# Edge and node stages of a graph network in one loop over node tiles

### Which function is being tuned?

```python
# layer 0: edge MLP (64 -> 256 -> 256), sum over the edges of a node, node MLP
sl = jnp.arange(n)                                        # self loops with zero attributes
e = jax.nn.relu(ea @ ee_w1 + ee_b1) @ ee_w2 + ee_b2
agg = jax.ops.segment_sum(x[src] + e, dst, num_segments=n)
h = (1.0 + eps) * x + agg
h = jax.nn.relu(_ln(h @ w1 + b1, g1, be1))                # 256 -> 1024
h = jax.nn.relu(_ln(h @ w2 + b2, g2, be2))                # 1024 -> 1024
y = h @ w3 + b3                                           # 1024 -> 256
x = _layernorm(x + jax.nn.relu(_ln(x + y, bn_g, bn_b)))
# layer 1: graph attention, 4 heads of 64
Wh = (x @ W.T).reshape(n, 4, 64)
e = leaky_relu(e_src + e_dst, 0.2)                        # att . Wh[src], att . Wh[dst]
alpha = segment softmax of e over dst
x = _layernorm(x + jax.nn.elu(segment_sum(alpha * Wh[src], dst)))
```

### What was edited?

- At the start, x plus the edge MLP's output bias is split into two fp32r terms that add up to it (ScalarE rounds the high one, VectorE subtracts), and both are stored to DRAM side by side: the rows that are gathered are 512 elements long instead of 256.
- The separate edge stage is gone. In one loop over the node tiles every engine first runs an inner loop over the node tile's blocks of four edge tiles (two pairs), then one step of the node pipeline. Sums stay in one PSUM bank over all blocks of a node tile; VectorE no longer adds them to SBUF. The number of blocks is read from the plan, four tiles to a block instead of two to a pair.
- The hidden rows are split the same way (ScalarE the high term, VectorE the low one), and the 0/1 matrix is fp32r, so each edge tile has four fp32r products of 256 columns where it had two f32 ones. VectorE makes the 0/1 matrices of a pair in one instruction.
- Index lists and edge attributes come in blocks of four tiles into eight slots; GpSimd gathers five blocks ahead of the sums. SyncE relays "block landed" as one semaphore.
- The node pipeline is recut to the three PSUM banks fewer that it has: the 1024-wide products and transposes go by halves, square roots are taken on ScalarE and reciprocals on VectorE instead of powers on GpSimd, and the attention scores are eight more columns of the Wh product.

The core of the diff (the functions of the old edge stage, which it deletes whole, stand above):

```diff
+BATCHES = NODE_TILES // BATCH
 UNIT = 2
-AHEAD = 4
+BLOCK = 4
+SLOTS = 8
+LOOK = 5
+START = 8
+SPLIT_HID = True
...
+class Pairs:
...
+    def __init__(self, eng, plan, name):
+        self.eng, self.plan = eng, plan
+        self.reg, self.left = eng.alloc_register(f"{name}_pairs"), eng.alloc_register(f"{name}_blocks")
+        eng.reg_mov(self.reg, START)
+    def loop(self, i):
+        self.eng.reg_load(self.left, self.plan[0:1, COUNT_ROW[BLOCK], bass.ds(i, 1)])
+        return self.eng.Fori(0, self.eng.snap(self.left, min_val=1, max_val=EDGE_TILES))
+    def begin(self, ahead):
+        base = self.eng.snap(self.reg, min_val=START, max_val=MANY)
+        self.at = {k: base if k == 0 else self.eng.snap(base + k) for k in ahead}
+    def done(self, sem, q):
+        self.eng.wait_ge(sem, self.at[q + 1])
+    def end(self):
+        self.eng.reg_add(self.reg, self.reg, UNIT)
...
+        x_parts = nc.dram_tensor("x_parts", (NODE_TILES * P, 2 * D), F32, kind="Internal").ap()
...
+                for b in range(BATCHES):
+                    act.wait_ge(x_added, b + 1)
+                    if b >= 2:
+                        act.wait_ge(high_out[b % 2], 16 * (b // 2))
+                        act.wait_ge(low_made, b - 1)
+                    nc.scalar.activation(x_high[b % 2][:, :], x_all[:, b, :], ACT.Copy).then_inc(high_made, 1)
...
+                for b in range(BATCHES):
+                    sp.wait_ge(high_made, b + 1)
+                    sp.dma_start(batch_rows(x_parts, b)[:, :, 0:D],
+                                 x_high[b % 2][:, :].bitcast(F32).rearrange("p (t d) -> p t d", d=D)).then_inc(
+                                     high_out[b % 2], 16)
+                    sp.wait_ge(low_made, b + 1)
+                    sp.dma_start(batch_rows(x_parts, b)[:, :, D:2 * D],
+                                 x_low[b % 2][:, :].bitcast(F32).rearrange("p (t d) -> p t d", d=D)).then_inc(low_out[b % 2], 16)
...
+                for b in range(BATCHES):
+                    pool.wait_ge(x_in[b], 16)
+                    part = x_all[:, b, :].rearrange("p (t d) -> p t d", d=D)
+                    g.tensor_tensor(part, part, ee_b2_all[:, :].rearrange("p (o d) -> p o d", o=1).to_broadcast(
+                        [P, BATCH, D]), ALU.add).then_inc(x_added, 1)
...
+                    v.tensor_tensor(x_low[c % 2][:, :], x_all[:, c, :], x_high[c % 2][:, :].bitcast(F32),
+                                    ALU.subtract).then_inc(low_made, 1)
...
                 v.tensor_tensor(ee_whb[low, :], ee_b1_raw[low, :], ee_whb[low, :].bitcast(F32), ALU.subtract)
-                v.tensor_scalar(self_row[:, 0:EMB], self_row[:, 0:EMB], 0.0, None, ALU.max)
...
+                v.memset(ones_r[:, :].bitcast(F32), 1.0)
+                chain.step(v.memset(self_parts[:, :].bitcast(F32), 0.0))
+                high, low = slice(0, 1), slice(32, 33)
+                for row in (high, low):
+                    chain.step(v.tensor_scalar(self_raw[row, D:], self_raw[row, D:], 0.0, None, ALU.max))
+                    chain.step(v.tensor_copy(self_parts[row, :], self_raw[row, :]))
+                v.tensor_tensor(self_parts[low, :], self_raw[low, :], self_parts[low, :].bitcast(F32), ALU.subtract)
...
-                dve.reg_mov(before, 0)
...
+        edges_and_nodes(nc, locals())
...
+        rel = sb("edge_rel", [P, BLOCK], F32)[:, :]
+        ea_high, ea_low = sb("ea_high", [P, 2, UNIT * P], F32R), sb("ea_low", [P, 2, UNIT * P], F32R)
...
+            hid_high, hid_low = sb("hid_high", [P, 2, UNIT, EMB], F32R), sb("hid_low", [P, 2, UNIT, EMB], F32R)
+        idx = [sb(f"idx{u}", [P, BLOCK], I32) for u in range(SLOTS)]
+        ps_sum = ps("ps_sum", [P, D + EMB])
...
+        ps_n = ps("ps_n", [P, KH // 2, P])
         ps_e = ps("ps_e", [P, 2, D])
-        ps_x = ps("ps_x", [P, 2, D])
-        ps_1 = ps("ps_1", [P, 2, 512])
-        ps_2 = ps("ps_2", [P, 2, 512])
...
+            def load(p):
+                u = p % SLOTS
+                tile, _ = walk.place()
+                sp.dma_start(idx[u][:, :], e["srcT"][:, bass.ds(tile, BLOCK)]).then_inc(idx_in[u], 16)
+                for q in range(2):
+                    sp.dma_start(ea[q * EDIM:(q + 1) * EDIM, u, :],
+                                 e["eaT"][:, bass.ds(tile * P, BLOCK * P)]).then_inc(ea_in[u], 16)
+                walk.advance()
+            def relay(p):
+                sp.wait_ge(ea_in[p], ea_due)
+                for k in range(BLOCK):
+                    sp.wait_ge(xg_in[BLOCK * p + k], rows_due)
+                sp.sem_inc(landed, UNIT)
...
+                    load(u + LOOK)
+                sp.reg_add(rows_due, rows_due, 16)
+                sp.reg_add(ea_due, ea_due, 32)
+            counts = [[sp.snap(rounds.trips * each + more) for more in (each, 0)] for each in (16, 32)]
+            for k in range(SLOTS):
...
+            def gather(p):
+                u = p % SLOTS
+                rounds.landed(idx_in, p)
+                pool.sem_inc(gather_free, 1)
+                for k in range(BLOCK):
+                    g.indirect_dma_start(xg[:, BLOCK * u + k, :], None, e["x_parts"].bitcast(F32R),
+                                         bass.IndirectOffsetOnAxis(ap=idx[u][:, k:k + 1], axis=0)
...
+            def hidden(q):
+                pairs.done(high_set, q)
+                pairs.done(low_set, q)
+                pairs.done(hid_set, q - 2)
+                if SPLIT_HID:
+                    pairs.done(lo_set, q - 2)
+                for k in range(UNIT):
+                    tile = slice(k * P, (k + 1) * P)
+                    t_.matmul(ps_hid[q % 2][:, k, :], ea_high[:, q % 2, tile], e["ee_whl"][:, :],
+                              start=True, stop=False)
+                    mm = t_.matmul(ps_hid[q % 2][:, k, :], ea_low[:, q % 2, tile], e["ee_whb"][:, :],
+                                   start=False, stop=True)
+                mm.then_inc(hid_mm, 1)
...
+            def add_up(q):
+                pairs.done(landed, 1)
+                pairs.done(hits_set, q)
+                pairs.done(hid_set, q)
+                if SPLIT_HID:
+                    pairs.done(lo_set, q)
+                slot = pe.snap(at_slot, min_val=0, max_val=(SLOTS - 1) * BLOCK)
+                for k in range(UNIT):
+                    hits = hits_r[:, q, k, :]
+                    row = xg[:, bass.ds(slot + (UNIT * q + k), 1), :].rearrange("p o d -> p (o d)")
+                    for part in range(2):
+                        t_.matmul(ps_sum[:, 0:D], hits, row[:, part * D:(part + 1) * D], start=False, stop=False)
+                    if SPLIT_HID:
+                        t_.matmul(ps_sum[:, D:], hits, hid_high[:, q, k, :], start=False, stop=False)
+                        mm = t_.matmul(ps_sum[:, D:], hits, hid_low[:, q, k, :], start=False, stop=False)
+                    else:
+                        mm = t_.matmul(ps_sum[:, D:], hits.bitcast(F32), hid[:, q, k, :], start=False, stop=False)
+                mm.then_inc(sum_mm, 1)
+            def blocks(i):
+                if past(i):
+                    pe.wait_ge(h0_used, i)
+                    pe.wait_ge(edge_set, i)
+                t_.matmul(ps_sum[:, :], e["ones_r"][0:32, :], e["self_parts"][0:32, :], start=True, stop=False)
+                with pairs.loop(i):
+                    pairs.begin(range(0, 4))
+                    hidden(1)
+                    add_up(0)
+                    hidden(2)
+                    add_up(1)
+                    pe.reg_add(at_slot, at_slot, BLOCK)
+                    pe.reg_mod(at_slot, at_slot, SLOTS * BLOCK)
+                    pairs.end()
+                t_.matmul(ps_sum[:, :], e["ones_r"][32:64, :], e["self_parts"][32:64, :], start=False,
+                          stop=True).then_inc(sum_closed, 1)
...
+                if runs(i, 0):
+                    blocks(i)
                 if runs(i, 2):
                     t = i - 2
                     pe.wait_ge(a1_n, t + 1)
                     if past(i, 3):
-                        pe.wait_ge(a2_c, t - 1)
-                    turn(turned_rows, a1, KH).then_inc(a1_t, 1)
+                        pe.wait_ge(a2_c[1], t - 1)
+                    turn_half(a1, 0).then_inc(a1_t[0], 1)
...
+                    turn(ps_e[:, 0, :], edge_sum, KD).then_inc(edge_t, 1)
                 if runs(i, 1):
...
+                        product(ps_w[n], hT, e["w1s"][:, :, half(n)], range(KD), KD).then_inc(a1_mm[n], 1)
...
+                    pe.wait_ge(a1_c[0], t + 1)
+                    turn_half(a1, 1).then_inc(a1_t[1], 1)
...
+                    product(ps_e[:, 1, :], edge_sumT, e["ee_w2s"], range(KD), KD).then_inc(e_mm, 1)
...
+                    pe.wait_ge(a1_c[1], t + 1)
+                    pe.wait_ge(a1_out[0], min(t + 2, NODE_TILES) if isinstance(i, int) else t + 2)
+                    if past(i, 2):
+                        pe.wait_ge(a2_out[0], t)
```

(198 more changed lines are left out.)

580 lines of the change are left out of this document (220 added, 360 removed).

### Where does the old version spend its time?

The page is one execution under the profiler, slowest core; times in us unless marked ns, Lnnn a source line. Parts: engine busy times, 40 slices in busy tenths (PEclk is TensorE's granted clock), DMA queues, the critical chain, the costliest instruction groups (busy, mean ns, idle before and its releaser), DMA issues. The chain is left out here.

```text
span 3858.6 us, 77426 instructions
## 1 busy us (share of the span) xinstructions
PE 3271.7 (85%) x14874; PEld 2329.5 (60%) x14874; DVE 2480.8 (64%) x8140; ACT 1685.8 (44%) x5349; POOL 2210.3 (57%) x3141
## 2 busy tenths in 40 slices
PE   5999999999997999999999999377777777777750
PEld 4777777777774555555555555265566666666640
DVE  6666666666663555555555554577777877777766
ACT  3333333333332333333333333166666666666653
POOL 6888888888882222222222221377777777777762
PEclk9999999999998999999999999699999999999885
DMA  6555555555551000000000000233333333334333
GB/s 198 152 153 151 151 152 150 150 152 150 150 150 23 22 22 22 22 21 20 20 20 22 22 22 18 66 102 102 102 101 102 103 103 104 102 103 106 104 103 114
DMA packets 240812, 352.26 MB, mean 91 GB/s; under 512 B 77138, under 2 KB 180308, under 8 KB 240788
## 3 DMA queue, kind: packets, MB, share of 16 engines
q0 software_dynamic: 87648, 241.42, 22.7%
q1 hardware_dynamic: 153140, 110.60, 10.4%
HBM read 330.61 MB, written 21.20 MB: 91 GB/s over the span
## 5 line engine op out<-in xcount | busy, mean ns | idle before, releaser
L1125 POOL DMA_INDIRECT sums<-wh_table,gidx x960 | 975.9, 1017 | 316.9 <-issue 287.1
L496 POOL DMA_INDIRECT arena<-in_x,idx x866 | 837.7, 967 | 205.6 <-issue 203.6
L807 PE MATMUL ps<-w2s,arena 128*128 128x512 f32 x1568 | 690.8, 593 | 3.0 <-ACT arena L879 3.0
L655 POOL TENSOR_TENSOR arena<-arena,powers 128x1 f32<-128x1 f32 (+1 forms) x203 | 41.7, 205 | 1028.9 <-DVE arena L944 832.8
L573 PE MATMUL ps_sum<-arena 128*128 128x256 f32 x1728 | 562.6, 407 | 42.8 <-DMA arena<-in_x,idx 24.8
L531 ACT ACTIVATE arena<-ps_hid 128x512 f32<-128x512 f32 x433 | 258.7, 597 | 733.8 <-PE ps_hid L558 554.4
L1273 PE MATMUL ps_att<-sums,hits_r 128*128 128x260 f32 x1870 | 525.9, 416 | 0.0
L575 PE MATMUL ps_sum<-arena 128*128 128x258 f32 x1728 | 518.0, 382 | 0.0
L629 DVE TENSOR_TENSOR sums<-sums,ps_sum 128x512 f32 x432 | 297.2, 688 | 330.6 <-PE ps_sum L575 328.5
L807 PEld LDWEIGHTS ps<-w2s,arena 128*128 128x128 f32 x1568 | 294.7, 190 | 335.4 <-issue 329.2
L1167 ACT ACTIVATE sums<-sums 128x64 f32<-128x64 f32 x1880 | 487.9, 337 | 6.1
(11 more groups left out here) (202 smaller groups left out, 5438.0 us busy)
## 6 DMA issues: line engine op xcount, KB each, us to landing
arena<-in_eaT SPq DMA_DIRECT2D x868, 64.0 KB
sums<-wh_table,gidx POOLq DMA_INDIRECT x960
arena<-in_x,idx POOLq DMA_INDIRECT x866
arena<-in_x SPq DMA_DIRECT2D x98, 128.0 KB
wh_table<-arena SPq DMA_DIRECT2D x49, 130.0 KB, 2.0
x_rows<-arena SPq DMA_DIRECT2D x49, 128.0 KB, 1.7
sums<-x_rows SPq DMA_DIRECT2D x7, 896.0 KB
out_rows<-sums SPq DMA_DIRECT2D x7, 896.0 KB
```

The source lines that it names most:

```text
L496: g.indirect_dma_start(xg[:, UNIT * (p % AHEAD) + k, :], None, x, bass.IndirectOffsetOnAxis(ap=idx[p % AHEAD][:, k:k + 1], axis=0)).then_i ...
L807: mm = t_.matmul(to, rowsT[:, k, :], weights[:, k, :], start=(k == 0), stop=(k == n - 1))
L1125: g.indirect_dma_start(rows_by_slot[:, GROUP * u + k, :], None, e["table"], bass.IndirectOffsetOnAxis(ap=idx[u][:, k:k + 1], axis=0)).then ...
```

### How fast was the old version?

| | us |
|---|---|
| median of 3 runs | 3867.68 (3861.78 to 3868.10) |
| the profiled execution | 3860.64, span 3858.6 |
| TensorE busy | 3271.7 (85%), mean granted clock 0.949 |
| VectorE busy | 2480.8 (64%) |
| ScalarE busy | 1685.8 (44%) |
| GpSimd busy | 2210.3 (57%) |

### What happened to the run time?

Change in run time: -0.23%.

The changed kernel takes 3858.48 us (median of 15 runs, 3850.51 to 3867.78) beside 3867.78 us of the kernel before on the same chips: a ratio of 0.9977, 95% interval 0.9968 to 0.9986. It is faster by about 9 us where 93 us were forecast.

A forecast was written before the change was run, and what follows sets the result against it. The prediction took TensorE to bound both old stages and VectorE to bound a block of the merged loop. Its terms, 1126 + 45 - 836 - 172 - 50 - 20 = 93 us saved, gave 3775 us, range 3640 to 3930 us.

The forecast's parts named there:

- Edge work: Edge blocks of the merged loop: VectorE bounds each, 3.3 us busy, 3.7 us with waits; 226 blocks, 836 us instead of 1126.
- The slower rival of the prediction: Merged loop: dependencies between ScalarE, VectorE and TensorE stretch a block to 4.3 us, seams to 6 us; near 4030 us.
- The crowded first node tiles: First node tiles: GpSimd's 0.97 us a tile stays below the loop's pace except here, costing 20 us.
- Number of blocks: Edge part of the loop: blocks of four tiles round up more, an estimated 226.
- The start: Before the loop: splitting and storing x delays the start by about 50 us.
- The junction between the stages: Between edge and node stage: the barrier and refill, some 45 us, go.
- Seams: Node tiles: bubbles between edge and node parts and where transpose halves share a bank; 3.5 us each, 172 us.

### Why was the prediction right in direction and wrong in size?

**The result.** The change makes the kernel 9 us faster (ratio 0.9977, interval 0.9968 to 0.9986). Forecast were 93 us, 3775 us in a range of 3640 to 3930. The direction and the range held, the size missed by a factor of ten. That the time fell at all owes something to luck: the errors on the edge work, the start and the junction between the stages add up to 147 us, more than the 93 forecast, and only the seams, which cost 61 us less than was allowed for them, left a gain.

**The main cause.** TensorE's work for four edge tiles fell from two pairs of 2.60 us to 24 products 0.12 us apart, 2.9 us. But a block of four tiles takes 4.0 us, because VectorE, TensorE and ScalarE wait for each other in turn: 0/1 matrix, sums, next hidden rows, ReLU, low term, next 0/1 matrix. So the edge work shrank by 179 us (1129 to 950) and not by the 270 that were forecast; the later start took 74 us of that back, and the recut node steps with their seams 111 us. That the order counts, and not only the work, shows when VectorE's instructions change places and stay the same. With the 0/1 matrix made ahead of the low term, and the low term of a node tile's first pair still made behind the tile before, a block cost 3.67 us and the kernel took 3829.3 us, 0.9886 of the kernel before. With that low term made inside the next tile instead, a block cost 3.65 us, but each node tile began later, and the kernel took 3861.0 us (0.9992). And TensorE's work does not set the 4.0 us: with the fp32r split of the hidden rows undone, so with more work for TensorE and less for VectorE, a block cost 3.6 us and the kernel took 3848.7 us (0.9941), less than with the split.

Point by point:

- *Edge work: the failed step.* The prediction took VectorE as the limit of a block, 3.3 us busy, and added 0.4 us for waits: 3.7 us. VectorE's busy time was right, but a block was not paced by the sum of its work. At 3.99 us instead of 3.7, 188 blocks cost 54 us more. The slower rival of the prediction named dependencies between the three engines, at 4.3 us a block; that was the right mechanism, with too large a price.
- *The crowded first node tiles.* The prediction gave GpSimd 0.97 us a gather, and 20 us for the lot. The busy time of a gather is 0.97 us, but 0.30 us of "issue" lie between two of them in the changed kernel, 1.27 us a tile in that stretch. The first 41 blocks take 4.89 us each, 49 us more than at 3.7, or 29 us more than was allowed. With gathered rows of half the width (the low term of x left out) the DMA share there fell from 1.08 to 0.68 and these two node tiles took 211 us instead of 212, so it was not the bytes. Nor was it the ring: with VectorE's other order, which shortened the later blocks, they took 213 us. Their 164 gathers at 1.27 us make 208 us. In the kernel before, the idle time stood in the same row as the 0.97 us (144.5 us before 616 gathers, 0.23 us each) and was left out of the sum. The Trainium skill, in "DMA: Bandwidth & Descriptors", section "SWDGE vs HWDGE vs iDMA", says that a GpSimd core computes the descriptor bytes of such a DMA in software; by that one would expect the pace to go with the number of rows and not with their width, and the trace agrees, 167 gathers in 212 us with either width.
- *Number of blocks.* 229 instead of the estimated 226, about 11 us at 3.7 us each.
- *The start.* Forecast 50 us later, measured 74. The first block comes at 116.5 us instead of 42.9. Splitting x reads 6.4 MB and writes 12.8, and the weights stand behind these stores and in front of the first edge attributes in the same queue. In the first 120 us (DMA view: packets, MB, share of 16 engines; then issues):

```profile
q1 hardware_dynamic: 26513, 30.81, 80.4%
...
x_parts<-x_high SPq DMA_DIRECT2D x7, 896.0 KB, 9.0
x_parts<-x_low SPq DMA_DIRECT2D x7, 896.0 KB, 8.5
w2s<-in_w SPq DMA_DIRECT2D x1, 4096.0 KB
ea<-in_eaT SPq DMA_DIRECT2D x16, 128.0 KB
```

  The prediction priced the split and forgot what stands behind it. SyncE issues the weights from 61 to 86 us, and VectorE, done with the setup at 64 us, waits at the barrier until then:

```profile
86.64 0.27 DVE L470 MEMSET ee_whb<- 64x256 f32 x1 [22.14 <-PEq L303]
```

  In the kernel before, SyncE issued them from 8 to 28 us, beside the setup. Without the low term of x (not computed, stored or gathered) they were issued from 43 to 65 us, and the first block came 23 us earlier. The weights were not moved by themselves.
- *The junction between the stages.* Forecast 45 us saved, measured 13: the edge stage's last sum is at 1172 us and the node stage's first transpose at 1185. What looked like a gap in the slices was the fill of the node pipeline, which the changed kernel has as well.
- *Seams.* Forecast 3.5 us a node tile, 172 us in all; measured 2.6 us a tile (27.2 instead of 24.6), 127 us for 49 of them, and 111 us in all, as the rest of the node work outside the regular tiles took some 16 us less. Of a tile's 2.6 us the timeline shows 0.86 for the two products that add the self loop's terms, 0.73 in which TensorE waits for ScalarE to take in the second half of a transpose, and 0.84 before the first sums, for the 0/1 matrix. None of the three was taken away by itself; in the faster order of VectorE the last one shrank to 0.24 us, and the rest of a tile still took 27.7 us.

The errors add up: 91 on the edge work (54 + 29 + 11, less 3 for the stage before), 24 at the start, 32 at the junction, less 61 at the seams, make 86 us: what lies between the 93 forecast and the 7 that this stretch gained.

**What stays open.** With VectorE's order changed a block costs 3.67 us, not the 3.3 that VectorE is busy. The waits point to the path of hidden rows, ReLU and low term: from 800 to 2000 us TensorE's sums waited 21.6 us for the low term and 7.4 us for the matrix. No run tested it.

### What carries over to other kernels?

When the busiest engine is relieved, the next limit can be, as here, not the second busiest engine but a ring of hand-overs between engines whose programs are in order. Write down one trip round such a ring, instruction by instruction with its hand-overs, before adding up any engine's busy time; here that gives 4.0 us where the engines' sums gave 2.9 and 3.3. Read an engine's pace as busy time plus the "issue" idle in the same row, and for a loop that is cut into short pieces judge a reordering by the whole piece: one that quickened each block and delayed the first one gained nothing.

### What did the runs show of the hardware?

- *A short wait can cost more than itself.* With 1.5 us of idle TensorE ahead of each node tile's sums, 18 of 44 tiles lost clock: one of them was granted 0.55 over the following 3.8 us (1.2 instead of 2.4 GHz for most of it), with products 0.21 us apart instead of 0.12. Such a tile of three blocks took 40.4 us instead of 39.05. The other 26 tiles, with the same wait, kept 1.00; what decides between them the runs do not show. With a wait of 0.84 us there (the changed kernel) or 0.24 us (the faster order) none of the 44 lost clock. The Trainium skill, in "TensorE: Matmul & The Clock Gate", section "Back-to-back issue gap", has N / 1.2 ns between isolated products of N columns at the lower clock and N / 2.4 + 2.5 ns at the higher one; for 256 columns an estimate by that is 213 and 109 ns. The trace, a stream of such products, agrees at the lower clock with 0.21 us, and has a little more at the higher one, 0.12.
- *VectorE was slow beside GpSimd at the start.* While GpSimd added the bias to x (10.1 to 35.1 us, 3.6 us an instruction), VectorE's instructions on 49 elements took 3.2 to 3.4 us; behind it the same ones took 0.24 to 0.27. Not all were slow: one on 7 elements, at 13.35 us, took 0.16. That GpSimd is the cause is read from this overlap; no run took its work away.

```profile
20.14 3.28 DVE L433 SCALAR_TENSOR_TENSOR arena<-arena 128x49 f32<-128x49 f32 x1
...
38.47 0.27 DVE L433 SCALAR_TENSOR_TENSOR arena<-arena 128x49 f32<-128x49 f32 x1
```
